# Folded input transform, FFN rows joined by transfers, list stage in parts, a new front order, and router logits taken partly from the input

### What does this kernel compute?

```python
def tok(x):                                    # x (64, 4000), padded; hop 128, frames of 256
    return einsum('bfl,l,lk->bfk', frames, sine_window, mdct_matrix)      # (64, 33, 128)

def attn(u):                                   # 2112 tokens x 128
    z, xBC, dt = split(u @ W_in.T)             # 256, 384, 4
    dt  = softplus(dt + dt_bias)
    xBC = silu(causal_conv4(xBC) + conv_b)
    x, B, C = split(xBC)                       # heads of 64, state 64
    h_t = h_{t-1} * exp(-exp(A_log) * dt_t) + dt_t * B_t x_t
    y = (C_t . h_t + x * D) * silu(z)
    return (y * rsqrt(mean(y * y) + eps) * norm_w) @ W_out.T

def ffn(x):                                    # 2112 tokens, 16 experts, capacity 132
    probs = softmax(x @ gate_w)
    scores, tok_idx = top_k(probs.T, cap)      # each expert takes its best 132 tokens
    y = (gelu(x[tok_idx] @ w1 + b1) @ w2 + b2) * scores
    return scatter_add(tok_idx, y) + gelu(x @ sw1 + sb1) @ sw2 + sb2

h = tok(x)
h = h + attn(layernorm(h))
h = h + ffn(layernorm(h))
```

### Which lines change?

- **Transform.** The host lays a frame out as 128 near and 128 mirrored far samples. VectorE folds them in place (`near + far * r`), in five parts, and one matmul per tile stands where two stood.
- **Front.** Eight small matmuls run before the first data, four more behind the transform; GpSimd takes part in the normalising; the table of ln and exp is loaded at the start; pair 0's silu functions, its gate and its turns go behind the decays, and pair 2's projection is issued before the mixer's blocks.
- **Router.** For tiles 10 to 21 the logits are linear in `h`: centred gate weights (mean over the features taken off) are multiplied through the transform matrix and applied to the folded input (`direct`), and through `W_out`, so that 16 columns more are carried beside `h` in `h_row` for pairs 5 to 10. The softmax scales their differences by the reciprocal deviation. Tiles 0 to 9 go the old way. The late tiles are turned for the FFN between search rounds.
- **FFN rows.** `h` of pairs 0 to 7 is stored to `out_rows`, the bias is added there by a transfer, ScalarE copies each pair's FFN rows out of PSUM, and an adding transfer issued by GpSimd joins them. Pairs 8 to 10 are added by VectorE as before. The bias addition over all of `h` on GpSimd goes away; three pairs' additions stay.
- **List.** The scans start from zero and the offset is added behind them; ranks and positions are float16; the one-hot tiles and their matmuls come in two parts of the token tiles; `l2(9)` is ahead of them and `l2(10)` is split.
- **Gathers.** 12 are issued ahead of the first scatter (11 before) and the rest after every second scatter; the gather of the left-over rows comes fourth.

The product B C of a pair takes all 128 rows, with zeros behind them. The diff, cut to its core:

```diff
-NORM2 = ((0, 12), (12, 16), (16, 20), (20, T))
-N2_V = (8, 9, 16, 18, 20)
-N2_A = (0, 1, 2, 3, 4, 5, 6, 7, 13, 14, 15, 17, 19, 21)
-N2_P = (10, 11, 12)
+N1_V = ((0, 2), (8, 10, 12, 14, 15), (16, 17, 18, 19, 20, 21))
+N1_A = ((1, 3, 4, 5), (9, 11, 13))
+N1_P = ((6, 7),)
+IDLE_START, IDLE_TURN = 8, 4
+NORM2 = ((0, 12), (12, 20), (20, T))
+EARLY = 10
+DIRECT = T - EARLY
+N2_V = (8, 9)
+N2_A = (0, 1, 2, 3, 4, 5, 6, 7, 11)
+N2_P = (10, 12, 13, 14, 15, 16, 17, 18, 19, 20, 21)
+TURN2 = ((0, 4, 0), (4, 8, 1), (8, 10, 2), (10, 14, 6), (14, 18, 6), (18, T, 6))
+LOOPED = 2
+LOG = E
+OUT = LOG + D + 1
...
-AHEAD = 11
+AHEAD = 12
+JOINED = 8
+TILES = ((0, 12), (12, T))
...
+            sp.wait_ge(h2_ok, 2 * JOINED)
+            sp.dma_start(out[0:JOINED * PAIR, :].rearrange("(t p) c -> p t c", p=TOK), h[:, 0:2 * JOINED, :]).then_inc(base_st, 16)
...
+                ahead = first_pair(i)
+                if pair(i) and not ahead:
+                    g_product(i, q)
+                if second_pair(i):
+                    gate(i)
...
+            pe.wait_ge(prep_p, 1)
+            idle(IDLE_START)
             pe.wait_ge(ld["wtok"], 16)
-            for t in range(T):
-                if t in x_ld:
-                    pe.wait_ge(x_ld[t], 16)
-                for half in range(2):
-                    mm = pe.matmul(ps_h(t), xT[:, half, t * TOK:(t + 1) * TOK], wtok[:, half * D:(half + 1) * D],
-                                   start=(half == 0), stop=(half == 1))
-                mm.then_inc(h_mm, 1)
+            for k, (t0, t1) in enumerate(XCUT):
+                if t1 == T:
+                    pe.wait_ge(ld["gate"], 32)
+                    pe.matmul(ps[:, 7, 128:128 + E], ones[:, 0:128], gate_w[:, :], start=True, stop=True).then_inc(rt_mm, 1)
+                pe.wait_ge(fold_ok, k + 1)
+                for t in range(t0, t1):
+                    pe.matmul(ps_h(t), xT[:, 0, t * TOK:(t + 1) * TOK], wtok[:, 0:D], start=True, stop=True).then_inc(h_mm, 1)
+            pe.wait_ge(rt_ok, 1)
...
+            def direct(t0, t1):
+                for t in range(t0, t1):
+                    mm = pe.matmul(ps[0:TOK, 7, 256 + (t - EARLY) * E:256 + (t - EARLY + 1) * E],
+                                   xT[:, 0, t * TOK:(t + 1) * TOK], wg[:, :], start=True, stop=True)
+                return mm
+            pe.wait_ge(rt_ok, 2)
+            direct(EARLY, 16)
...
+            def dt_logits(k):
+                for t in range(*NORM1[k]):
                     pe.wait_ge(uT_sb, t // 4 + 1)
                     mm = pe.matmul(ps[0:TOK, 6, t * NH:(t + 1) * NH], tile_of(uT, t), w_in[:, 640:644],
                                    start=True, stop=True)
-            mm.then_inc(dt_mm, 1)
+                return mm
+            turn_tiles(0)
+            direct(16, T).then_inc(rt_mm, 1)
+            pe.wait_ge(ld["w_in"], 16)
+            pe.wait_ge(uT_sb, 2)
+            project(0)
+            turn_tiles(1)
+            dt_logits(0)
+            turn_tiles(2)
+            dt_logits(1)
+            dt_logits(2).then_inc(dt_mm, 1)
             project(1)
-            pe.wait_ge(dtx_ok, 1)
+            gate(0)
...
+            project(2)
+            pe.wait_ge(ld["w_nat"], 16)
+            pe.wait_ge(seg_ok, 4)
+            for c in range(2):
+                pe.matmul(ps[:, 7, c * E:(c + 1) * E], w_nat[:, c * 128:(c + 1) * 128], gate_w[:, :], start=True, stop=False)
+                mm = pe.matmul(ps[:, 7, c * E:(c + 1) * E], w_nat[:, c * 128:(c + 1) * 128], gneg[:, :], start=False, stop=True)
+            mm.then_inc(rt_mm, 1)
+            g_product(0, 0)
+            turn_x(0, 0)
...
-            turn2(0, 8)
-            logits(0, 4)
-            turn2(8, 12)
-            pe.wait_ge(u2T_sb, 2)
+            turn2(0)
+            turn2(1)
+            logits(0)
+            turn2(2)
+            logits(1)
+            logits(2).then_inc(lg_mm, 1)
             l1(0)
-            logits(4, 8)
-            turn2(12, 16)
-            logits(8, 16)
-            turn2(16, T)
-            logits(16, T).then_inc(lg_mm, 1)
+            l1(1)
...
+                if m % 4 == 1 and m < 10:
+                    turn2(3 + m // 4)
                 if m % 2:
+                    l2((m + 1) // 2)
+                else:
                     l1(m // 2 + 2)
...
+            def list_part(k, n):
+                pe.wait_ge(hot_ok, 2 * k + n + 1)
+                es = slice(HALF * k, HALF * (k + 1))
+                for t in range(*TILES[n]):
+                    mm = pe.matmul(ps[:, 6 + k, 0:HALF * SLOTA], hotB[:, es, :, t].rearrange("p e n -> p (e n)"),
+                                   hotV[:, es, :, t].rearrange("p e n -> p (e n)"), start=(t == 0), stop=(t == T - 1))
+                if n:
+                    mm.then_inc(lst_mm, 1)
...
-            for k in range(2):
-                pe.wait_ge(hot_ok, k + 1)
-                es = slice(HALF * k, HALF * (k + 1))
-                for t in range(T):
-                    mm = pe.matmul(ps[:, 6 + k, 0:HALF * SLOTA], hotB[:, es, :, t].rearrange("p e n -> p (e n)"),
-                                   hotV[:, es, :, t].rearrange("p e n -> p (e n)"), start=(t == 0), stop=(t == T - 1))
-                mm.then_inc(lst_mm, 1)
-                if k:
-                    left_columns()
-                index_column(k)
-                if k == 0:
-                    l2(9)
-            l2(10)
...
+            list_part(0, 0)
+            list_part(0, 1)
+            index_column(0)
+            l2(10, (0,))
+            list_part(1, 0)
+            list_part(1, 1)
+            left_columns()
+            index_column(1)
+            l2(10, (1,))
...
+            act.preload_act_table_set("natural_log_exp_and_others")
...
-            swish_bc(0, 0)
-            swish_x(0, 0)
-            act.wait_ge(ld["rows"], 16)
-            act.wait_ge(a_step, 1)
-            act.activation(zs[:, 0, 0:1], ident[:, 0:1], ACT.Ln, bias=1.0).then_inc(a_step, 1)
-            act.activation(exp_a[:, :], a_log, ACT.Exp).then_inc(exp_a_ok, 1)
             act.wait_ge(dtx_ok, 1)
             act.activation(dt_abs, dt_x, ACT.Abs).then_inc(a_step, 1)
-            act.wait_ge(a_step, 3)
+            act.wait_ge(a_step, 1)
             act.activation(dt_exp, dt_abs, ACT.Exp, scale=-1.0).then_inc(a_step, 1)
-            act.wait_ge(a_step, 4)
+            act.wait_ge(a_step, 2)
             act.activation(dt_log, dt_exp, ACT.Ln, bias=1.0).then_inc(log_ok, 1)
             last_taps(1)
             for c in range(SEGS):
                 act.wait_ge(seg_mm, c + 1)
                 act.activation(decays[:, seg_part(c), :].rearrange("p t n -> p (t n)"), seg_bank(c), ACT.Exp)\
                    .then_inc(seg_ok, 1)
+            act.wait_ge(bc_zero, 1)
+            swish_bc(0, 0)
+            swish_x(0, 0)
+            keep_z(0)
+            keep_x(0)
...
+            def copy_rows(p):
+                act.wait_ge(l2_mm, p + 1)
+                if p >= 2:
+                    act.wait_ge(acc_st[p % 2], 16 * (p // 2))
+                act.activation(stage[:, p % 2, :, :].rearrange("p j c -> p (j c)"), ps[0:TOK, 4 + p % 2, 0:2 * D],
+                               ACT.Copy).then_inc(rows_ok, 1)
...
+                if m % 2:
+                    gelu((m + 3) // 2, (0, 1))
+                    if m % 4 == 3 and m < 12:
+                        keep_turned2(3 + m // 4)
+                else:
+                    gelu(m // 2 + 1, (2, 3))
+                    copy_rows(m // 2)
...
+            pool.wait_ge(base_st, 16)
+            eleven = out[0:JOINED * PAIR, :].rearrange("(n r) c -> n (r c)", r=11)
+            pool.dma_start(eleven, a["sb2"][0:11, :].rearrange("(o r) c -> o (r c)", o=1).broadcast_to([JOINED * PAIR // 11, 11 * D]),
+                           accum_op=ALU.add, max_dma_last_dim=11 * D * 4).then_inc(bias_st, 16)
+            pool.wait_ge(pow_ok, 6)
+            pool.wait_ge(mean_ok, 6)
+            norm2(N2_P[1:])
             pool.wait_ge(ld["sb2"], 16)
-            pool.tensor_tensor(h[:, :, :], h[:, :, :], sb2[:, :].unsqueeze(1).broadcast_to([TOK, T, D]), ALU.add)\
-                .then_inc(hb_ok, 1)
+            def round_of(m):
+                pool.wait_ge(srch_v, 4 * m + 1)
+            def shared_bias(p):
+                pool.tensor_tensor(h[:, 2 * p:2 * p + 2, :], h[:, 2 * p:2 * p + 2, :],
+                                   sb2[:, :].unsqueeze(1).broadcast_to([TOK, 2, D]), ALU.add).then_inc(hb_ok, 1)
+            def join_rows(p):
+                pool.wait_ge(rows_ok, p + 1)
+                pool.dma_start(out[p * PAIR:(p + 1) * PAIR, :].rearrange("(j p) c -> p j c", p=TOK),
+                               stage[:, p % 2, :, :], accum_op=ALU.add).then_inc(acc_st[p % 2], 16)
+            pool.wait_ge(bias_st, 16)
+            join_rows(0)
+            pool.wait_ge(u2p_ok, len(N2_P))
+            round_of(3)
+            shared_bias(8)
+            join_rows(1)
+            round_of(4)
+            shared_bias(9)
```

(145 more changed lines are left out.)

426 lines of the change are left out of this document (242 added, 184 removed).

### What did one profiled run look like?

One profiled execution on the slowest core, in us unless ns is written; L12 is line 12 of the kernel. 1 busy time (PEld: TensorE's weight loads), 2 busy tenths in 40 slices (PEclk: granted clock), 3 DMA queues, 4 the chain that ended last, 5 costly groups with the idle time before them and its releaser, 6 DMA issues.

```text
span 242.2 us, 4521 instructions
## 1 busy us (share of the span) xinstructions
PE 187.5 (77%) x1438; PEld 171.1 (71%) x1438; DVE 137.0 (57%) x493; ACT 130.0 (54%) x345; POOL 110.4 (46%) x139
## 2 busy tenths in 40 slices
PE   2995949889999999979378898986999998881000
PEld 2995833589999999979268787885979998870000
DVE  0286227377799999795478888879152433333000
ACT  2158696988888888557736666522005555330000
POOL 2036402134676868869910000000557788777510
PEclk9999556979999999999559999998679999998555
DMA  6999983000000000000034101000212233333373
GB/s 159 350 425 425 429 337 108 0 3 0 1 3 0 0 0 0 4 1 0 3 106 120 33 19 33 17 19 17 52 30 66 47 50 46 35 33 33 27 121 57
DMA packets 13399, 19.44 MB, mean 80 GB/s; under 512 B 1613, under 2 KB 11733, under 8 KB 13125
## 3 DMA queue, kind: packets, MB, share of 16 engines
q1 hardware_dynamic: 10084, 15.83, 18.4%
q0 software_dynamic: 3296, 3.38, 9.9%
HBM read 14.71 MB, written 5.58 MB: 84 GB/s over the span
## 4 chain that ended last, share of the span: by engine, by line
PE 49%; DVE 17%; issue 8%; ACT 8%; POOL 7%; DMA 5%; SPq 0%; DVEq 0%; ACTq 0%; POOLq 0%
PE ps L479 9%; PE ps L425 4%; PE ps L615 3%; PE ps L457 3%; PE ps L401 3%; DVE xT L1155 3%; PE ps L416 3%; DMA odd_dram<-work,idx 3%; PE ps L606 3%; PE ps L380 2%; PE ps L356 2%; PE ps L389 2%; PE ps L506 2%; POOL odd_dram L965 2%; PE ps L354 2%
## 5 line engine op out<-in xcount | busy, mean ns | idle before, releaser
L948 POOL DMA_INDIRECT work<-table_dram,idx x16 | 15.7, 981 | 53.1 <-DVE idx L1236 48.6
L828 ACT ACTIVATE work<-ps,biases 128x132 f32<-128x132 f32 x64 | 18.4, 374 | 32.1 <-PE ps L606 32.1
L876 POOL TENSOR_TENSOR work<-work 128x198 f32<-128x198 f32 (+1 forms) x22 | 15.7, 714 | 33.9 <-DVE work L1000 33.7
L1000 DVE SCALAR_TENSOR_TENSOR work<-ps,cols,work 128x186 f32<-128x186 f32 (+1 forms) x66 | 22.6, 400 | 6.2 <-ACT work L658 6.2
L479 PE MATMUL ps<-sw,work 128*99 128x128 f32 x176 | 24.6, 299 | 0.0
L479 PEld LDWEIGHTS ps<-sw,work 128*99 128x99 f32 x176 | 22.4, 185 | 0.2 <-issue 0.2
L801 ACT ACTIVATE work<-ps,biases 128x198 f32<-128x198 f32 x44 | 15.7, 418 | 8.3 <-PE ps L468 8.3
L656 ACT ACTIVATE work<-ps,cols 128x198 f32<-128x198 f32 x33 | 17.1, 519 | 5.1 <-PE ps L354 4.0
L615 PE MATMUL ps<-work,w 128*128 128x132 f32 x128 | 17.6, 280 | 2.9 <-DVE work L1283 2.6
L468 PE MATMUL ps<-uT,sw 128*128 128x198 f32 x88 | 18.6, 358 | 0.0
L615 PEld LDWEIGHTS ps<-work,w 128*128 128x128 f32 x128 | 15.6, 189 | 3.8 <-issue 2.2
(11 more groups left out here) (184 smaller groups left out, 470.7 us busy)
## 6 DMA issues: line engine op xcount, KB each, us to landing
w<-in_w SPq DMA_DIRECT2D x2, 4096.0 KB, 20.0
table_dram<-table SPq DMA_DIRECT2D x1, 1225.1 KB
odd_dram<-zero SPq DMA_DIRECT2D x1, 1056.0 KB
out_rows<-odd_dram POOLq DMA_DIRECT2D x1, 1056.0 KB, 8.5
xT<-in_xT SPq DMA_DIRECT2D x2, 495.0 KB, 7.8
out_rows<-work SPq DMA_DIRECT2D x10, 99.0 KB
xT<-in_xT SPq DMA_DIRECT2D x1, 594.0 KB, 6.8
sw<-in_sw SPq DMA_DIRECT2D x2, 256.0 KB, 5.2
```

What stands on the lines that cost most here:

```text
L828: g_ = act.activation(hid[:, e % 2, c, 0:CAP], ps[:, b + c // 2, (c % 2) * CAP:(c % 2 + 1) * CAP], ACT.Gelu_apprx_tanh, bias=b1[:, e * HC ...
L1000: dve.scalar_tensor_tensor(dst[:, :, n:S], src[:, :, 0:S - n], conv_w[:, 4 * c + 3 - n:4 * c + 4 - n], dst[:, :, n:S], ALU.mult, ALU.add). ...
```

### What were the times without the change?

| | before |
|---|---|
| time, median of 3 runs | 242.93 us (242.71 to 246.0) |
| profiled execution, its own time | 244.31 us |
| its span | 242.2 us |
| TensorE matmul busy | 187.5 us (77%), 1438 instructions |
| VectorE busy | 137.0 us (57%) |
| ScalarE busy | 130.0 us (54%) |
| GpSimd busy | 110.4 us (46%) |
| DMA | 19.44 MB, 10084 packets on the hardware queue, 3296 on the software queue |

### What was expected?

The prediction took the kernel as a chain through stages with different limits and summed by stage: about 16 us of gain, less 3 for new waits, giving 230 us, range 223 to 237.

### Did it help?

The kernel now needs 7.7% less time.

The kernel after took 223.53 us (median of 4 runs, 222.93 to 223.91), the kernel before 242.82 us (240.47 to 246.0): 19.3 us less, ratio 0.923 with a 95% interval of 0.916 to 0.930. The profiled execution took 222.93 us, with a span of 221.1 us against 242.2 us, so the two traces differ by 21.1 us: the profiled execution of the kernel before, at 244.31 us, was above its median. Some executions of a kernel take longer at a lower mean granted clock; the ratios leave them out, and so do the times of the kernels further down, unless all executions are given.

A forecast was written before the change was run, and what follows sets the result against it.

The forecast's parts named there:

- the router logits: Between mixer and search: the last tiles skip normalising, turning and the last logits (matmuls alone 1.77 us); about 3 us go.
- VectorE's stall: Before the search: VectorE's one-column operation of 2.13 us disappears, with the long GpSimd addition beside it.
- the transform's term: Front: one matmul per tile halves the 10.15 us over 64 matmuls, about 5 us; folds give some back, counted as 3.
- moved silu functions: Front: silu functions moved behind the decays cost about as much as the warmer clock and the advanced projection give.
- The tables: Front: two table loads of 1.28 us each, between the step sizes' projection and their softplus, leave the chain: 2.5 us.
- The mixer: Mixer: TensorE is full and its matmuls stay; 16 more output columns for six pairs cost some tenths; no gain.
- The step to the search: Logits stage between mixer and search: late tiles' way and VectorE's one-column operation go, together 4 to 5 us.
- The search: Search: VectorE loses additions, TensorE carries as much FFN work between rounds and three turns more; within 1 us.
- the way to the other side: Adding transfers queue on GpSimd, ScalarE's copies wait, search rounds stretch by over 1 us each; near 250 us; slower: chance 0.03.
- List and experts: List: float16 position matmuls, FFN product moved ahead, lists in parts, 4 to 5 us; experts: one fewer early gather, about 1.5 us.
- The deduction of 3 us for new waits: Whole kernel: 3 us taken off the sum of about 16 us, since some will be lost to new waits.

### Why was the prediction right in its direction and short in its size?

It said 230 us, 223 to 237; the kernel took 223.53 us, at the edge of the range. The forecast gain was 13 us, the measured one 19.3. The mechanism of the router logits and of VectorE's stall was right; the transform's term was wrong, the clock had no term of its own, and that the total still fell inside the range was in part luck: 3 us of the sum were not there, and terms that it lacked or had too small gave more.

**Main cause.** The gain has two large parts. The larger one that the runs show is the step from the mixer to the search, 21.34 us before and 13.12 us after: the router logits of the last twelve tiles no longer wait for normalising, turning and their own matmuls. They are carried through the mixer as 16 more columns, and only the reciprocal deviation is still missing behind it. From the last residual addition to the first maximum over the logits it was 7.64 us and is 1.82 us, and an operation of VectorE that was held up for 2.13 us is gone. With the twelve tiles put back on the old way (and the transform's matmuls doubled in both kernels) the step took 21.68 us against 13.07 us, and the time rose from 222.63 to 231.7 us; the front of that trace was 2.5 us later at a lower clock, and its search 1.5 us shorter. The old way took 11.03 us there, at a clock of 0.50 from 104 to 116 us, so the 8.6 us are what it is worth in the changed kernel, and 5.8 us what the traces before and after show.

The second part is the front, 8.47 us shorter in the traces, or 5.7 us against another trace of the same old front. TensorE's granted clock has a share in it. Without its 12 idle matmuls the changed kernel took 226.0 instead of 223.53 us and started the mixer 4.0 us later. In the kernel before, the table order alone gave nothing (ratio 0.996), and 28 idle matmuls on top of it took 238.87 us (0.982). How the rest of the front divides among the tables, the order and GpSimd's share is open.

**The transform (forecast 3 us, nothing left of it in the time).** The prediction took the matmuls of the transform as what bounds the front, and halving them as the gain. This step failed: issuing each of them twice gave 222.63 us, no slower than 223.53, and the logits of the step sizes came 0.8 us later. The transform ended 2.3 us earlier, at 14.82 instead of 17.16 us, but the doubled matmuls show that the time does not hang on this. (The 64 instructions of the row that the forecast used, 10.15 us, are two to a matmul: 32 of the 44 matmuls.) The logits did come 4.65 us earlier in the changed kernel, but 4.1 of these were missing in the trace without the 12 idle matmuls, with the folded transform still in place. The clock, which the prediction named only in passing as paying for moved silu functions, was the larger term: 2.5 us for the 12 idle matmuls.

**The tables (forecast 2.5 us).** The mechanism was right: logits to decays fell from 4.93 to 1.85 us in the traces. Three loads went from there, not two; the third stood at 33.39 us, between two functions of the softplus. But the forecast took it as a sum of its own. By itself it gives nothing that can be measured in the total: in the kernel with the table order alone the decays' matmuls ran at half clock from 32 to 36 us, and TensorE waited 2.77 us for the silu functions behind them. Nor did the changed kernel get measurably slower without its joint table (221.49 to 225.84 us over four executions). Whether the tables pay with a warm TensorE, or with the projection and gate moved ahead, was not tried alone.

The Trainium skill's page "ScalarE: Activation LUTs" (What ACT_TABLE_LOAD costs) gives a switch of tables 1283 ns and a drain besides, about 2.66 us in all. The load agrees with the 1.28 us here; the drain does not show: with the load back between two functions, the first ended at 25.58 us, the next started at 26.89 us, 1.31 us in all, and the measurement decides.

**The mixer (forecast none).** In sum right, -0.40 us, but as the balance of terms that were not seen. Taking the product of B and C over 128 rows made each step 0.17 us shorter (put back to 64 rows: 224.83 us, and 1.05 us more in the mixer). Against it, the third pair came 6.59 us behind the second, 5.48 us before, and with the wider outputs a step took 5.41 us where it took 5.31 us without them.

**The step to the search (forecast 4 to 5 us, measured 8.2).** The mechanism was right, the size too small. The late tiles' way was put at about 3 us; from the last residual addition it was 5.8 us. The 2.13 us of the one-column operation were read rightly: in the kernel before, with GpSimd's addition moved behind the probabilities, it took 0.16 us. The same run shows that moving this addition there does not pay: it held the next operation for 5.30 us, and the kernel took 2% longer. The changed kernel splits it and gives most of it to a transfer; which of the two was needed is not shown.

The Trainium skill's page "SBUF — State Buffer" (SBUF: two separate sides) says that GpSimd holds a port pair for its whole instruction against VectorE's operations with two SBUF inputs or in a two-port mode, and that the other side blocks fully. The traces agree: both held operations ended within 0.2 us of the addition (122.22 against 122.20 us, 124.61 against 124.44 us), while a maximum and a copy from PSUM ran. The first has two inputs in SBUF; the second has one, and that it ran in a two-port mode no trace shows.

**The search (forecast within 1 us)** was right: 0.63 us. The adding transfers, named as the way to the other side, did not stretch it: ScalarE waited 1.28 us for one of them, once, although the chain of waits runs through the bias transfer (7.75 us) and the first of them (6.07 us).

**List and experts (forecast 4 to 5 and 1.5 us)** came to 3.25 and 1.40 us, read from the traces alone; no run isolates them.

**The deduction of 3 us for new waits** had no row behind it. Without it and with the sum of 16 us the forecast would have been 227 us.

### What carries over to other kernels?

Where a stage waits for the last tiles only to take a small product of them, look whether that product is linear in something known earlier: carry it as extra columns and apply the scale that comes late at the end. Before counting fewer matmuls as a gain, double them in a run, and if nothing moves, they were free. Read the granted clock of the same stretch in more than one execution before a difference of a few us is put down to an edit. A long GpSimd operation between SBUF tensors is to be priced by the operations of VectorE that it held in a trace, here 2.13 us in one place and 5.30 us in another.

### What was not expected of the hardware?

- Matmuls that feed nothing paid: without 12 of them the changed kernel took 226.0 instead of 223.53 us, and with 28 of them the kernel before, in the new table order, went from a ratio of 0.996 to 0.982. In the changed kernel the clock was 0.56 from 24 to 28 us while TensorE's records showed 4.00 us busy of 4; ahead of that it had run matmuls of 4 columns (28 records from 22.81 us on).
- The same front gets different clocks from execution to execution. With the transform's matmuls doubled it had 1.00 from 24 to 32 us in one trace, and 0.67 and 0.50 in that of a kernel with the same front. The front of the kernel before ended at 49.42 us in one trace and at 46.62 us in another. The kernel with only the late tiles turned again ran from 224.13 to 232.33 us at mean clocks of 0.909 to 0.854.
- A product over 64 rows costs the one behind it 0.17 us, 0.53 against 0.36 us for the same projection, while its own time (0.52 us) is that of the product over 128 rows.
